# Graph convolution with residual layer norm on eight cores: V's addition of each far shell as one tile and then the rest

### What does this kernel compute?

```python
def reference(x, adj, W):                 # x (8, 2048, 128), adj (2048, 2048), W (128, 128), fp32
    HW = jnp.einsum('bnf,fo->bno', x, W)
    A_norm = relu((adj + adj.T) * 0.5)
    D = jnp.sum(A_norm, axis=1)
    d = jnp.where(D > 0, jnp.where(D > 0, D, 1.0) ** (-0.5), 0.0)
    L_norm = jnp.eye(2048) - d[:, None] * A_norm * d[None, :]
    out = relu(jnp.einsum('nm,bmo->bno', L_norm, HW))
    return layernorm(x + out, axis=-1)    # no gain or bias, eps 1e-5
```

### What does the change do?

`column_adds` issues two VectorE additions where there was one: first a single tile (column tile k + 1 of V), then the remaining T - k - 2 tiles. The semaphore is incremented by the last of them, as before. For k = 14, where one tile is left, there is still one addition.

```diff
                     if k > OWN:
                         dve.wait_ge(v_ready, k - OWN)
-                    beyond = V[:, (k + 1 - V0) * P:]
-                    dve.tensor_tensor(beyond, beyond, tiles(k, k, k + 1, False, T - k - 1), ALU.add)\
-                       .then_inc(v_ready, 1)
+
+                    at = k + 1
+                    for n in (1, T - k - 2):
+                        if n > 0:
+                            beyond = V[:, (at - V0) * P:(at - V0 + n) * P]
+                            last = dve.tensor_tensor(beyond, beyond, tiles(k, k, at, False, n), ALU.add)
+                            at += n
+                    last.then_inc(v_ready, 1)
```

### What did one profiled run look like?

The page is one execution under the profiler, slowest core; times in us unless marked ns, Lnnn a source line. Parts: engine busy times, 40 slices in busy tenths (PEclk is TensorE's granted clock), DMA queues, the critical chain, the costliest instruction groups (busy, mean ns, idle before and its releaser), DMA issues. The chain is left out here.

```text
span 101.3 us, 1120 instructions; the slowest of 8 cores (98.7 to 101.3 us)
## 1 busy us (share of the span) xinstructions
PE 69.1 (68%) x328; PEld 51.8 (51%) x328; DVE 64.3 (63%) x135; ACT 53.6 (53%) x131; POOL 31.3 (31%) x38
## 2 busy tenths in 40 slices
PE   0030480499559999457877988997999999995000
PEld 0010270294253665035646667885888888993000
DVE  0220833913547419598999999999788540299980
ACT  5120057255057095828467477566764423788970
POOL 6000602702515203152441522443222120037760
PEclk9999999999985999999999999999999999999655
DMA  3978999999999999998999999999400000000145
GB/s 91 330 209 253 360 349 284 326 308 332 349 311 341 308 315 307 368 289 271 305 357 280 305 341 326 345 331 275 175 0 0 0 0 0 0 0 0 51 156 207
DMA packets 6052, 23.19 MB, mean 229 GB/s; under 512 B 672, under 2 KB 1312, under 8 KB 4896
## 3 DMA queue, kind: packets, MB, share of 16 engines
q1 hardware_dynamic: 6048, 23.14, 71.4%
HBM read 22.09 MB, written 1.05 MB: 228 GB/s over the span
## 5 line engine op out<-in xcount | busy, mean ns | idle before, releaser
L255 POOL TENSOR_TENSOR d<-degree,mhalf 128x1 f32<-128x1 f32 x16 | 16.0, 1001 | 44.1 <-DVE degree L446 25.3
L562 PE MATMUL psum<-S_hi,xh 128*128 128x512 f32 (+1 forms) x60 | 22.6, 377 | 2.5 <-DVE xl L391 2.5
L562 PE MATMUL psum<-S_lo,xh 128*128 128x512 f32 (+1 forms) x60 | 20.9, 348 | 0.0
L562 PE MATMUL psum<-S_hi,xl 128*128 128x512 f32 (+1 forms) x60 | 20.8, 347 | 0.0
L528 PE MATMUL psum<-ident,far_sum 128*128 128x128 f32 x48 | 9.7, 361 | 11.9 <-DVE far_sum L413 11.9
L327 ACT ACTIVATE psum<-psum 128x512 f32<-128x512 f32 x12 | 7.0, 584 | 18.3 <-PE psum L528 18.2
L558 PE MATMUL psum<-S_own,xd 128*128 128x512 f32 (+1 forms) x40 | 16.2, 555 | 0.0
L528 PEld LDWEIGHTS psum<-ident,far_sum 128*128 128x128 f32 x48 | 7.3, 183 | 14.2 <-DVE far_sum L413 14.1
L303 ACT ACTIVATE xh<-X,d 128x512 fp32r<-128x512 f32 x12 | 8.7, 721 | 11.2 <-POOL d L255 8.7
L413 DVE TENSOR_TENSOR far_sum<-shells 128x512 f32<-128x512 f32 x8 | 9.4, 1222 | 8.0 <-DMA shells<-in_adj 8.0
L339 ACT ACTIVATE shells<-shells 128x1536 f32<-128x1536 f32 (+11 forms) x12 | 10.8, 896 | 6.1 <-DVE shells L426 6.0
(11 more groups left out here) (41 smaller groups left out, 68.6 us busy)
## 6 DMA issues: line engine op xcount, KB each, us to landing
shells<-in_adj SPq DMA_DIRECT2D x5, 1536.0 KB, 13.2
X<-in_x SPq DMA_DIRECT2D x16, 256.0 KB, 10.9
shells<-in_adj SPq DMA_DIRECT2D x1, 1408.0 KB, 13.8
shells<-in_adj SPq DMA_DIRECT2D x1, 1280.0 KB, 12.8
shells<-in_adj SPq DMA_DIRECT2D x1, 1152.0 KB, 7.3
shells<-in_adj SPq DMA_DIRECT2D x2, 512.0 KB, 6.2
shells<-in_adj SPq DMA_DIRECT2D x1, 1024.0 KB, 11.0
shells<-in_adj SPq DMA_DIRECT2D x1, 896.0 KB, 9.5
```

The lines of the kernel that those rows point to most:

```text
L255: pool.tensor_tensor(d[:, k:k + 1], degree[:, k:k + 1], mhalf[:, 0:1], ALU.pow).then_inc(d_ready, 1)
L562: last = pe.matmul(Y[u], xs[:, n % XRING, b * F:(b + 1) * F], S[:, n, t0 * P:t1 * P], start=False, stop=(m == T - 1 and i == 2))
```

### What were the times without the change?

| | before |
|---|---|
| time, median of 3 runs | 102.4 us (102.27 to 103.09) |
| span of the profiled execution, slowest core | 101.3 us |
| spans of all cores | 98.7 to 101.3 us |
| busy PE / DVE / ACT / POOL | 69.1 / 64.3 / 53.6 / 31.3 us |
| DVE busy, 50 to 60 us and 60 to 70 us | 9.63 and 9.96 us of 10 |
| PE busy, 70 to 80 us and 80 to 90 us | 9.37 and 10.00 us of 10 |
| DMA share, 60 to 70 us and 70 to 80 us | 1.01 and 0.18 |

### Did it help?

Change in run time: +2.2%.

The changed kernel took 105.22 us (median of 4 runs, 103.85 to 105.26) against 102.51 us for the kernel before (102.27 to 103.09): a ratio of 1.0225, with a 95% interval of 1.0162 to 1.0289 (a ratio here is taken over all runs and is not the quotient of the two medians). So it is slower beyond the noise; whether by more than 2% the interval leaves open. The prediction was 102.9 us. The profiled execution of the change spans 103.5 us on its slowest core, against 101.3 us before.

What follows compares the result with a forecast made beforehand. VectorE was taken to set the pace from about 42 to 70.5 us, TensorE afterwards. Added operations 0.53 us, shell 12 at most 0.07 more, early d 0.07 back: +0.5 us, predicting 102.9 us, range 102.3 to 103.6.

Steps and rivals of the forecast that it cites:

- The prediction's first thought: GpSimd's power for d, held during V's addition: a one-tile operation first may let it in over 1 us earlier.
- took 0.07 us back: Gain from an early d, kept small because ScalarE's next ReLU waits for VectorE's sum, not for d: 0.07 us.
- under 0.05 us a shell: VectorE's own idle time in shells 9 to 11, the only shells where d was said to be late.
- The price of the operations: Fixed part of each added VectorE operation, 0.067 us; eight split additions (shells 4 to 11) before 70.5 us: 0.53 us.
- The risk that GpSimd, let in between the two halves: Holds VectorE up some 0.2 us each time between split additions: 104.4 us; slower by over 1% had chance 0.15.
- The other side: Early d lets ScalarE finish short waits ahead of the degree: 0.8 us back against 0.6 paid, 102.2 us; no separate chance.
- busy without a gap: TensorE from 70.5 us, released by V's addition of shell 11, up to the final stage; later VectorE losses mostly hide.

### Why was the prediction wrong?

**The main cause.** The larger part of the 2.25% is this: on the cores that end last, GpSimd's power of shell 10 (the operation that makes d from the degree) is kept waiting by VectorE and takes 2.46 us instead of 1.06, VectorE then idles 1.25 us waiting for xh, TensorE waits 2.1 us instead of 0.74, and 0.6 to 1.1 us after it has resumed its granted clock falls to half for 3.4 us. The three cores with this chain took 3.4 to 4.3 us longer than before from shell 5 to the end, the five without it 1.2 to 1.6 us. With the change left as it is and three waits of VectorE on its own last addition put in behind V's additions of shells 9 to 11, the kernel cost 1.06% (0.70 to 1.41) over the one before, instead of 2.25% (1.62 to 2.89), and no long power and no halved clock at 70 us were left.

**The chain of it, step by step.** The prediction's first thought was right: a short operation first lets GpSimd in early, and its power falls from 1.73 to 0.55 us in shell 5. It then called that harmless, because little waits for d, and took 0.07 us back for it in its sum. That is the step that failed. In the kernel before, d is just late enough in shells 9 and 10 that ScalarE's ReLU, and behind it VectorE's degree, waits a moment. The two operations in question, from the timeline of the kernel before:

```profile
65.80 0.75 DVE L391 SCALAR_TENSOR_TENSOR xl<-X,d,xh 128x512 fp32r<-128x512 f32 x1
66.56 0.28 DVE L446 TENSOR_SCALAR degree<-psum,row_part 128x1 f32<-128x1 f32 x1
```

Here the degree starts 0.01 us after xl ends (65.80 + 0.75 = 66.55), and the power behind it took 1.06 us. In the change it starts at 65.98, before xl ends at 66.06, and the power took 2.46 us. This pause, which the prediction counted as idle time to be won back, is what goes with GpSimd getting its turn at V's end. The prediction put it at under 0.05 us a shell; since operations with no wait between them overlap by 0.08 us in the timeline, it is 0.06, 0.09 and 0.11 us in shells 9, 10 and 11. Without it, VectorE's operations ran through V, the sum of the next shell and S_lo (the low part of S), and GpSimd came in only when VectorE had run out of work. Over the kernel before, the change, and the builds with the split in shells 10 and 11 alone, in all other shells, and with the single tile last, 25 of 25 powers of shells 10 and 11 with an overlapping degree took 2.20 to 2.47 us, and 55 of 55 behind a degree that had waited took 1.07 us at most. Three things speak for the missing gap, and against the split of that shell itself, as the condition: a core with V whole in shell 10 had the long power too (2.40 us) once d of shell 9 was early; with the single tile last, where d is only 0.13 us early, all 8 cores had it and the kernel cost 2.36%; and a pause of VectorE behind V removed it, with the degree's wait still missing. That this power is what costs is shown by that last build; that the missing wait of the degree is what shuts it out is a rule of shells 10 and 11 alone, not shown as the mechanism.

The Trainium skill, "SBUF — State Buffer", section "SBUF: two separate sides", says that VectorE and GpSimd share one pair of ports as an exclusive lock, that a VectorE operation with two SBUF inputs takes it against a GpSimd operation that reads SBUF, and that the loser blocks for the whole instruction. The trace agrees that the power is held: it ends 0.40 to 0.43 us after the VectorE operation that held it, at any length. That the wait can run on over two further VectorE operations (2.46 us, through the sum and S_lo) is what the traces here show beside it.

**How much each part is.** An interval is the time from VectorE's sum of one shell to that of the next. From shell 5 to the end core 4, the slowest of the change, took 60.76 us against 57.33 us before (median of the cores), 3.43 us more: interval 11 to 12, with the idle VectorE, 1.42 us; the last two intervals and the end, where TensorE's clock had been halved, 0.39 + 0.34 + 0.53 = 1.26 us; interval 7 to 8 0.40 us; the rest 0.35 us. The 1.26 us is near the 1.4 us that separates cores with and without the halved clock when the single tile comes last. A core whose long power fell in shell 11 (core 6) lost only 1.23 us. The span grew by 2.2 us and not by 3.43, as core 4 came to shell 5 at 42.74 us and the slowest core of before at 43.92. One to three of eight cores decide the kernel's time.

**The price of the operations was nearly right.** The prediction took 0.067 us for each added operation, 0.53 us ahead of 70.5 us. The intervals grow by 0.07 to 0.09 us where nothing else happens, and with the power taken off GpSimd, splitting V's additions made the stretch from shell 5 to 15 0.87 us longer, 0.32 us of it in one interval (6 to 7). It missed one term: in shell 7 VectorE paused 0.32 us more between the degree and V's first operation, on all 8 cores, so that interval grew by 0.40 us instead of 0.07.

**The rivals named.** The risk that GpSimd, let in between the two halves, holds VectorE up by some 0.2 us each time (104.4 us) had the right direction and the wrong mechanism: VectorE was not held up at any of these boundaries (V's second operation follows the first after 0.20 us, as a one-tile operation should), but by its own missing input a shell later. The other side, 0.8 us of short waits won back, came in small part: the waits of 0.33 and 0.23 us in shells 5 and 6 are still there, since the ReLU waits for VectorE's own sum; in the late shells, where d was late, the interval from a shell whose degree no longer waits did not grow with the added operation (3.39, 3.12 and 2.86 us from shell 9 to 12, before 3.40, 3.15 and 2.90), so about 0.1 us came back in each. TensorE's clock was in no term of the sum: the prediction took TensorE "busy without a gap" as given, where a wait of 2 us ahead of it changed its speed for the next 3.4 us.

**What stays open.** Why the power is let in at V's end after a degree that waited, and not after one that did not, is shown only as a rule of these traces; in shell 9 an overlapping degree gave powers of 0.55 to 1.27 us, never the long one. Why the power of shell 9 gets in early (0.55 us) on some cores of one execution and not on others, which decides where the long one falls, is open. Why only some of the cores with a long wait get the clock halved is open too, as is the origin of the pause in shell 7. That the other runs' slowest cores had the long power in shell 10 is inferred from their spans (102.1 us in the run of 103.85 us, 103.4 and 103.5 us in those of 105.2 us), not seen.

### What carries over to other kernels?

When a change makes an off-path engine deliver earlier, ask which small waits disappear with it: a tight loop of engines that share a resource can depend on a pause of a few hundredths of a microsecond. Where GpSimd feeds a chain between long two-input VectorE operations, look at the longest of its durations over all cores, not at the mean (on the slowest core the mean of the 16 powers fell from 1.00 to 0.89 us while the kernel got slower), and give it a place of its own with a wait if its turn is not assured. The cost of a VectorE operation from its start-to-start times was good to a few hundredths of a microsecond, but a sum of such costs holds only as long as no engine changes its order of turns or its clock.

### What did the runs show of the hardware that was not expected?

- GpSimd's one-column power takes 0.55 us alone, ends about 0.41 us after the VectorE operation that holds it, and was held over three operations, 2.20 to 2.47 us, when VectorE had issued them with no wait ahead of the degree (shells 10 and 11).
- After a wait of 2.1 us TensorE's granted clock fell to 0.5, its lower level of 1.2 GHz, for 3.4 us: 15 products took 4.44 us instead of 2.87. With the single tile last, 3 of 8 cores with the same loss of 1.4 us showed the fall. The Trainium skill, "TensorE: Matmul & The Clock Gate", section "Part 1: The HAM clock gate (the "warmup" mystery)", says that a gate sets the clock to full or half rate by how busy the engine has been; the trace agrees in the two levels and in that the fall follows the wait. What it costs is taken from the rows.
- A VectorE pause sits at a fixed place in its stream: before the same recorded instruction, V's addition in shell 7, in the change, with the single tile last, with the split in all shells but 10 and 11, and with the pauses, on all 8 cores, 0.51 us from the degree's start to V's start where it is 0.19 otherwise.
- In a build with 26 more VectorE instructions an 8 KB fetch of instructions fell into the last 2.5 us on all 8 cores, and the tail was 1.0 us longer. That the fetch made the tail longer is argued from the coincidence; if it did, two builds can differ by their number of instructions alone.
